# Last attention of a two-layer decoder: quarters of the probability turns moved between DMA and TensorE, and their copies joined

## The chip, the cores and the metric

The kernel runs on one core of a Trainium2 chip. The metric is the device time of one execution in microseconds, given as the median of several runs. The profile is of one execution, whose own time is given beside its span.

## The reference

The program is two decoder layers over 8 sequences of 128 tokens with 256 features. Only the cross attention of the second layer is touched by the change. It is quantised: q and k are rounded to 127 steps a row, the probabilities to 255 steps a row, and all 1,024 tokens attend to all 1,024 context rows, in 16 heads of 16 features.

```python
q = (x @ Wq + bq).reshape(1, B * N, H, hd)          # B*N = 1024 tokens, H = 16, hd = 16
kv = (cond @ Wkv + bkv).reshape(1, -1, 2, H, hd)
...
attn = jnp.einsum('bhqd,bhkd->bhqk', q, k)
attn = jax.nn.softmax(attn.astype(jnp.float32), axis=-1)
attn = _fq_unsigned(attn, axis=-1)                  # round(attn * 255 / rowmax), back by the same scale
out = jnp.einsum('bhqk,bhkd->bhqd', attn, v)
out = jnp.transpose(out, (0, 2, 1, 3)).reshape(B, N, C)
return out @ Wp + bp
```

## The kernel before

Every engine has a program of its own, written out by hand, and semaphores (`E_...`) tie them together. There is no scheduler: the order on each engine is the order of the code.

The last attention is 128 rounds, `n = 16 * t + h`, one for each block `t` of 128 tokens and each head `h`. A round goes through these steps:

1. `e_scores(n)` on TensorE: two products of 128x512 into two PSUM banks, one of three such pairs. It waits until the exponential of round n-3 has read the pair (`E_u`).
2. `e_max(n)` on VectorE (line 1698): the row maximum of 128x1024.
3. One small GpSimd instruction (line 470): the bias of the exponential.
4. The exponential on ScalarE (line 1271): 128x1024 from PSUM to `e_u[:, n % 4, :]`, 16-bit integers (the rounded probabilities), with the row sum. There are NU = 4 places in `e_u` and in `e_uT`.
5. The turn: the 128x1024 probabilities must be transposed, as eight blocks of 128x128, into `e_uT[:, n % 4]`. Before the change four blocks go through TensorE (`e_turn`, line 876) into half a bank, from which ScalarE (odd rounds, bank 7, line 329) or VectorE (even rounds, bank 6, line 331) copies them out; and the other four go by one DMA transpose that SyncE issues (line 373), SBUF to SBUF.
6. `e_values(n)` on TensorE: eight products with a moving operand of 16 columns. In TensorE's order it stands LAG = 3 rounds later, ahead of `e_turn(n+3)` and `e_scores(n+6)`.

SyncE's program in this stage is 128 times: wait for `E_u` of round n, wait for `E_oP` of round n-4 (its place in `e_uT` is free), issue the transpose. In front of its exponential of round n, ScalarE waits for `E_bi` (the bias), and, because the place in `e_u` must be free, for the turn of round n-4, by `E_uTP` (TensorE's part) and by `E_uD0` to `E_uD3` (the DMA's part, one semaphore for each place). After the rounds SyncE issues the first weight loads of the experts (line 367).

In the profile all tiles cut from one large SBUF tensor are called `ar`, and PSUM is `ps`. Line 494 is TensorE's helper `mm`, so scores and values both have that line and differ by shape: 128x512 bf16 and 128x16 f16.

Of the kernel before, what the change touches and what calls it, by code (L numbers as in the profile page):

```python
# [12 lines left out]
BF16 = mybir.dt.bfloat16  # L13
F16 = mybir.dt.float16
U16 = mybir.dt.uint16
U32 = mybir.dt.uint32
# [4 lines left out]
P = 128  # L21
NT = 8
# [50 lines left out]
def program(nc, x, ctx_in, w256, w64, wup, wfc, bcol, brow, cst, factors, experts, shdown, out):  # L73
    with ExitStack() as ctx:
# [5 lines left out]
        def S(name):  # L80

            if name not in sems:
                sems[name] = ctx.enter_context(nc.semaphore(name))
            return sems[name]
# [11 lines left out]
        idb = sb("idb", [P, P], BF16)  # L96
# [21 lines left out]
        def bank(i, n=1):  # L118
            return ps[:, i * BANK:(i + n) * BANK]
# [18 lines left out]
        def tok(t, n=1):  # L138
            return slice(t * P, (t + n) * P)
# [61 lines left out]
        NU = 4  # L201
# [3 lines left out]
        e_uT = take(NU * 1024, U16, "p (b k n) -> p b k n", b=NU, k=NT)  # L205
        e_q4 = take(4 * 1024, BF16, "p (b t h r d) -> p b t h r d", b=2, t=2, h=EH, r=4)
        e_u = e_q4.rearrange("p b t h r d -> p (b t h r d)").bitcast(U16).rearrange("p (b n) -> p b n", b=NU)
# [90 lines left out]
        block = ctx.enter_context(nc.Block())  # L298

        ON_PE = 4
        DMA_FROM = 0
        LAG = 3
        e_out = bank(6)[:, NT * P // 4:NT * P // 4 + 8 * ED]

        def turned_by(n):

            if n < DMA_FROM:
                return range(NT // 2), range(NT // 2, NT)
            return (range(0), range(ON_PE)) if n % 2 else (range(ON_PE), range(0))  # L310

        def carried(scalar, n):

            return sum(len(turned_by(m)[1 if scalar else 0]) > 0 for m in range(n))

        def e_turned(eng, n):

            scalar = eng is nc.scalar
            if len(turned_by(n)[1 if scalar else 0]) == 0:
                return  # L320
            eng.wait_ge(S("E_uTP"), 2 * n + 1 if scalar and n < DMA_FROM else 2 * n + 2)
            if n >= NU:
                eng.wait_ge(S("E_oP"), n - NU + 1)
            k = turned_by(n)[1 if scalar else 0]
            k = slice(k.start, k.stop)
            i = bank(7 if scalar else 6).bitcast(U32)[:, 0:P * (k.stop - k.start) // 2]
            o = e_uT[:, n % NU, k, :].rearrange("p k n -> p (k n)").bitcast(U32)
            if scalar:
                eng.activation(o, i, ACT.Copy).then_inc(S("E_uTs"), 1)  # L329
            else:  # L330
                eng.tensor_copy(o, i).then_inc(S("E_uT"), 1)  # L331

        @block.sync
        def _(sp):
            sp.dma_start(xs[:], x.rearrange("t p d -> p t d")).then_inc(S("x_in"), 16)
            sp.dma_start(cs[:], cst).then_inc(S("cst_in"), 16)
            sp.dma_start(ctxr, ctx_in.rearrange("t p d -> p t d")).then_inc(S("ctx_in"), 16)
            sp.dma_start(bc[:], bcol).then_inc(S("bc_in"), 16)
            n = W_COLS["bq"][0]  # L340
            sp.dma_start(W[:, :, 0:n], w256[:, :, 0:n]).then_inc(S("wA_in"), 16)
            sp.dma_start(br[:], brow.partition_broadcast(P)).then_inc(S("br_in"), 16)
            sp.wait_ge(S("ctxT"), 4)
            for s in range(2):
                for r in range(2):
                    sp.dma_start(
                        w64s[64 * s:64 * s + 64, :].rearrange("p (u j r c) -> p u j r c", u=2, j=4, r=2)[:, :, :, r, :],
                        w64[0:ROPE, :].rearrange("p (u r j s c) -> p u r j s c", u=2, r=2, j=4, s=2)[:, :, r, :, s, :]
                    ).then_inc(S("wA2_in"), 16)
                for u in range(2):  # L350
                    sp.dma_start(
                        a_bt[8 * s + 4 * u:8 * s + 4 * u + 4, :].rearrange("j (r c) -> j r c", r=2),
                        w64[ROPE:ROPE + 1, :].rearrange("o (u r j s c) -> (o u) j r s c", u=2, r=2, j=4, s=2)[u, :, :, s, :]
                    ).then_inc(S("wA2_in"), 16)
            sp.dma_start(wups, wup).then_inc(S("wA2_in"), 16)
            sp.dma_start(wfcs, wfc).then_inc(S("wA2_in"), 16)
            sp.dma_start(W[:, :, n:W_ALL], w256[:, :, n:W_ALL]).then_inc(S("wB_in"), 16)
            sp.dma_start(shd[:], shdown).then_inc(S("shd_in"), 16)
            sp.wait_ge(S("A_x"), NT)
            sp.dma_start(fac, factors).then_inc(S("fac_in"), 16)  # L360

            sp.wait_ge(S("E_k4T"), 8)
            sp.wait_ge(S("E_q4T"), NT)
            sp.wait_ge(S("E_v"), 2)
            def load(first, end):
                for i in range(first, end):
                    sp.dma_start(slots[i], experts[i]).then_inc(S(f"slot{i // 2}"), 16)

            for n in range(NT * EH):
                sp.wait_ge(S("E_u"), n + 1)  # L370
                if n >= NU:
                    sp.wait_ge(S("E_oP"), n - NU + 1)
                sp.dma_start_transpose(e_uT[:, n % NU, ON_PE:NT, :],
                                       e_u[:, n % NU, ON_PE * P:]).then_inc(S(f"E_uD{n % NU}"), 16)

            sp.wait_ge(S("E_wp"), 2)
            load(0, 5)
            sp.wait_ge(S("ln_row"), NT * LNS)
            h_rows = h_dram.rearrange("(t p) d -> p t d", p=P)
            sp.dma_start(h_rows[:, :, 0:D], hrow[:]).then_inc(S("h_out"), 16)  # L380
            load(5, EARLY)
            sp.wait_ge(S("F_wG"), 1)
            sp.dma_start(h_rows[:, :, D:D + NE], f_wG).then_inc(S("h_out"), 16)
            load(EARLY, SLOTS)
            for g in range(NG):

                for i in range(SLOTS + 2 * g, min(SLOTS + 2 * g + 2, NE // 2)):
                    if i % 2 == 0:
                        sp.wait_ge(S("F_yP"), g + 1)
                    sp.dma_start(slots[i % SLOTS], experts[i]).then_inc(S(f"slot{i % SLOTS // 2}"), 16)  # L390
            for t in range(NT):
                sp.wait_ge(S("F_x"), t // 2 + 1)
                sp.dma_start(out[t], xs[:, t, :]).then_inc(S("out"), 16)
            sp.wait_ge(S("out"), 16 * NT)
# [97 lines left out]
        def _(pe):  # L492
# [56 lines left out]
            for t in range(NT):  # L549
                i = mm(bank(t // 4)[:, tok(t % 4)], a_ckv[0:64, tok(t)], wups[0:64, 256:384])  # L550
# [316 lines left out]
                i.then_inc(S("E_S"), 1)  # L867

            def e_turn(n):
                pe.wait_ge(S("E_u"), n + 1)  # L870
                if n >= 1:
                    pe.wait_ge(S("E_uTs"), carried(True, n))
                    pe.wait_ge(S("E_uT"), carried(False, n))
                for ks, b in zip(turned_by(n)[::-1], (7, 6)):
                    for k in ks:
                        i = pe.transpose(bank(b).bitcast(BF16)[:, tok(k - ks[0])],  # L876
                                         e_u[:, n % NU, tok(k)].bitcast(BF16), idb[:])
                    if len(ks):
                        i.then_inc(S("E_uTP"), 1 if n < DMA_FROM else 2)

            def e_values(n):
                t, h = n // EH, n % EH
                pe.wait_ge(S("E_uTs"), carried(True, min(n + LAG, N)))
                pe.wait_ge(S("E_uT"), carried(False, min(n + LAG, N)))
                if n >= DMA_FROM:
                    pe.wait_ge(S(f"E_uD{n % NU}"), 16 * ((n - DMA_FROM) // NU + 1))
                if n % 8 == 0 and n > 0:
                    pe.wait_ge(S("E_o"), n // 8)
                for k in range(NT):
                    i = mm(e_out[:, ED * (h % 8):ED * (h % 8) + ED], e_uT[:, n % NU, k, :].bitcast(F16),  # L890
                           e_v[:, k, ED * h:ED * h + ED], k == 0, k == NT - 1)
                i.then_inc(S("E_oP"), 1)

            N = NT * EH
# [169 lines left out]
            for g in range(NG):  # L1064
                n = NT + g
# [21 lines left out]
        def _(act):  # L1087
# [176 lines left out]
            for n in range(NT * EH):  # L1264
                t, h = n // EH, n % EH
                act.wait_ge(S("E_bi"), n + 1)
                if n >= NU:
                    act.wait_ge(S("E_uTP"), 2 * (n - NU + 1))
                    if n >= DMA_FROM + NU:
                        act.wait_ge(S(f"E_uD{n % NU}"), 16 * ((n - DMA_FROM) // NU))  # L1270
                act.activation(e_u[:, n % NU, :], bank(2 * (n % 3), 2), ACT.Exp, bias=e_bi[:, n:n + 1],  # L1271
                               scale=e_sq[:, t, h:h + 1], accum_out=e_sum[:, n:n + 1]).then_inc(S("E_u"), 1)
                if n >= 1:
                    e_turned(act, n - 1)
# [684 lines left out]
```

## Time and profile before

| | us |
|---|---|
| median of 3 runs | 680.24 |
| lowest, highest | 676.97, 683.29 |
| the profiled execution | 676.77 |
| its span, first to last instruction | 675.0 |
| the last attention's rounds, first to last exponential | 332.5 to 514.7 |

The span is what the profile covers; 1.8 us of the execution lie around it. The engines' busy shares over the whole span are TensorE 81%, VectorE 72%, ScalarE 57% and GpSimd 20%. They average over stages with different limits, so the stage of the change has to be read by itself.

### The profile page before, as it was taken

Reading aid. Unit: us, or ns where it says so; the run is one execution under the profiler, and the core shown is the slowest. Engines: PE = TensorE matmul, PEld = TensorE weight load, DVE = VectorE, ACT = ScalarE, POOL = GpSimd, SP = SyncE. Lnnn points to the kernel's source line nnn. Section 1 sums busy time; section 2 is a strip of 40 time slices with the busy share of each in tenths; the row PEclk is TensorE's granted clock in tenths of the full one; section 3 lists DMA queues with packets and bytes.
Section 4 is the critical chain, followed back from the end, with each engine's and each line's share of the span. In section 5 each row is a group of like instructions: output and inputs, shape, how many; then the busy total and the mean of one; then the engine's idle time right before and its main releaser. Section 6 shows DMA issues by size and latency. Waiting matters only on the chain.

```text
span 675.0 us, 14526 instructions
## 1 busy us (share of the span) xinstructions
PE 546.4 (81%) x5621; PEld 340.4 (50%) x5621; DVE 488.6 (72%) x967; ACT 384.5 (57%) x720; POOL 132.5 (20%) x212
## 2 busy tenths in 40 slices
PE   3977889979799688967567777677776879899997
PEld 3333556646677464566333333334334744465555
DVE  4283554476668878788899999999994697654454
ACT  2235457725766474357699999999995332211110
POOL 1051123006100571003011111111110014311100
PEclk9998899999899988989699999999997899899999
DMA  6700000030000000000055455555566882799931
GB/s 219 262 1 1 1 1 1 2 124 2 1 3 3 2 0 1 0 1 1 16 91 92 95 95 90 92 95 95 96 95 182 299 321 85 299 376 407 418 157 63
DMA packets 84099, 70.67 MB, mean 105 GB/s; under 512 B 74048, under 2 KB 78656, under 8 KB 79552
## 3 DMA queue, kind: packets, MB, share of 16 engines
q1 hardware_dynamic: 83264, 67.12, 33.8%
q0 software_dynamic: 768, 2.62, 1.3%
q8 instruction: 46, 0.75, 0.5%
q14 instruction: 21, 0.17, 0.1%
HBM read 50.58 MB, written 2.36 MB: 78 GB/s over the span
## 4 chain that ended last, share of the span: by engine, by line
PE 50%; DVE 18%; issue 12%; ACT 9%; DMA 5%; POOL 4%; SPq 0%; ACTq 0%; DVEq 0%; POOLq 0%
PE ps L494 40%; ACT ar L1271 5%; DMA ar<-ar 4%; DVE ar L1698 3%; PE ps L502 3%; PE ps L589 2%; PE ps L876 2%; ACT ar L1089 2%; ACT ar L329 1%; POOL ar L415 1%; DMA ar<-in_ctx 1%; DVE ar L331 1%; DVE ar L1419 1%; PE ps L727 1%; PE ps L1000 1%
## 5 line engine op out<-in xcount | busy, mean ns | idle before, releaser
L494 PE MATMUL ps<-ar 128*128 128x16 f16 (+11 forms) x3932 | 330.2, 289 | 73.6 <-ACT ar L329 32.1
L494 PEld LDWEIGHTS ps<-ar 128*128 128x128 f16 (+5 forms) x3932 | 182.0, 126 | 194.9 <-issue 101.2
L1698 DVE TENSOR_REDUCE ar<-ps 128x1 f32<-128x1024 f32 x128 | 154.0, 1222 | 6.3 <-PE ps L494 4.7
L1271 ACT ACTIVATE ar<-ps,ar 128x1024 uint16<-128x1024 f32 x128 | 153.5, 1201 | 7.5 <-DMA ar<-ar 2.6
L1089 ACT ACTIVATE ar<-ps 128x512 f32<-128x512 f32 (+3 forms) x88 | 49.9, 604 | 38.4 <-PE ps L947 10.6
L470 POOL TENSOR_SCALAR ar<-ar 128x1 f32<-128x1 f32 x128 | 33.9, 265 | 170.7 <-DVE ar L1698 170.7
L1135 ACT ACTIVATE ar<-ps,ar 128x128 f32<-128x128 f32 x128 | 34.7, 382 | 39.7 <-DVE ar L1445 39.7
L876 PE MATMUL ps<-idb,ar 128*128 128x128 bf16 x512 | 49.8, 220 | 1.5 <-ACT ar L1271 1.5
L1445 DVE TENSOR_REDUCE ar<-ps 128x8 f32<-128x1024 f32 x16 | 19.6, 1225 | 40.6 <-PE ps L494 40.6
L1089 ACT ACTIVATE ar<-ps,pw 128x256 f32<-128x256 f32 x16 | 7.6, 473 | 60.7 <-PE ps L494 60.7
L486 POOL DMA_INDIRECT ar<-h_dram,toki x16 | 22.9, 1434 | 83.2 <-DVE pw L1833 56.8
L1200 ACT ACTIVATE ar<-ps 128x1024 f32<-128x1024 f32 x32 | 31.0, 1020 | 14.2 <-PE ps L494 14.2
L494 PE MATMUL ps<-hT,W 128*128 128x512 f32 (+1 forms) x80 | 35.6, 599 | 0.0
L1782 DVE COPY ar<-ps 128x256 f32<-128x256 f32 x16 | 6.8, 424 | 37.7 <-PE ps L947 37.7
L415 POOL TENSOR_TENSOR ar<-ar 128x512 f32<-128x512 f32 x16 | 20.3, 1270 | 67.2 <-DVE ar L1419 67.1
L876 PEld LDWEIGHTS ps<-idb,ar 128*128 128x128 bf16 x512 | 30.1, 97 | 3.8 <-ACT ar L1271 3.8
L494 PE MATMUL ps<-W,hT 128*128 128x256 f32 (+2 forms) x128 | 30.0, 383 | 0.0
L502 PE MATMUL ps<-cs,hrow 128*128 128x128 f32 x96 | 18.2, 370 | 11.4 <-DVE hrow L1350 8.5
L331 DVE COPY ar<-ps 128x256 uint32<-128x256 uint32 x64 | 26.2, 409 | 1.4 <-PE ps L876 1.4
L1419 DVE SCALAR_TENSOR_TENSOR ar<-ps,ar 128x512 f32<-128x512 f32 x32 | 22.1, 744 | 4.3 <-PE ps L494 3.9
L1271 ACT ACTIVATION_READ_ACCUMULATOR ar<-ps,ar 128x1 f32 x128 | 24.7, 193 | 0.0
L589 PE MATMUL ps<-cs,ar 128*128 128x128 f32 x128 | 18.0, 286 | 8.1 <-issue 6.4
(193 smaller groups left out, 757.2 us busy)
## 6 DMA issues: line engine op xcount, KB each, us to landing
ar<-in_experts SPq DMA_DIRECT2D x23, 1152.0 KB, 8.7
W<-in_experts SPq DMA_DIRECT2D x6, 1152.0 KB, 9.0
ctx_place<-in_experts SPq DMA_DIRECT2D x3, 1152.0 KB, 11.9
W<-in_w SPq DMA_DIRECT2D x1, 3264.0 KB, 11.4
ar<-in_factors SPq DMA_DIRECT2D x1, 2048.0 KB, 8.1
ar<-ar SPq DMA_TRANSPOSE x128, 2.4
xs<-in_x SPq DMA_DIRECT2D x1, 1024.0 KB, 5.5
ar<-in_ctx SPq DMA_DIRECT2D x1, 1024.0 KB, 8.4
```

Source lines behind the costliest of these rows:

```text
L331: eng.tensor_copy(o, i).then_inc(S("E_uT"), 1)
L470: pool.tensor_scalar(e_bi[:, n:n + 1], e_nm[:, n:n + 1], e_sq[:, t, h:h + 1], LN255, ALU.mult, ALU.add).then_inc(S("E_bi"), 1)
L494: return pe.matmul(o, l, r, start=start, stop=stop, **kw)
L502: i = pe.transpose(bank(first + 2 * c + k)[:, tok(t % 4)], src[:, t, k * P:(k + 1) * P], ident)
L589: i = pe.transpose(bank(g % 2)[:, tok(j)], a_p[:, b % 2, 4 * g + j, :], ident)
L876: i = pe.transpose(bank(b).bitcast(BF16)[:, tok(k - ks[0])], e_u[:, n % NU, tok(k)].bitcast(BF16), idb[:])
L1089: return act.activation(o, i, ACT.Copy, scale=scale).then_inc(S(n), 1)
L1135: i = act.activation(a_p[:, b % 2, h, :], bank(4 + g)[:, tok(j)], ACT.Exp, bias=a_nm[:, b, h:h + 1])
L1200: act.activation(b_e[:, n % 4, :, :], bank(2 * (n % 3), 2).rearrange("p (h n) -> p h n", h=8), ACT.Exp, scale=BD ** -0.5).then_inc(S("B_e" ...
L1271: act.activation(e_u[:, n % NU, :], bank(2 * (n % 3), 2), ACT.Exp, bias=e_bi[:, n:n + 1], scale=e_sq[:, t, h:h + 1], accum_out=e_sum[:, n: ...
L1419: dve.scalar_tensor_tensor(rows4(a_rt[:, p % 2, s, :]), rows4(bank(first + s)), a_qb[:, s, p % 8:p % 8 + 1], a_tb[:, tok(s)].unsqueeze(1). ...
L1698: dve.tensor_reduce(e_nm[:, n:n + 1], bank(2 * (n % 3), 2), AX.X, ALU.max, negate=True).then_inc(S("E_nm"), 1)
```

## The change

The rule by which a round is turned is changed. In three rounds of four (n % 4 = 0, 1, 2) all eight blocks go by one DMA transpose of 128x1024, and TensorE turns nothing. In the fourth (n % 4 = 3) all eight blocks go through TensorE into the whole of bank 7, SyncE issues nothing, and one copy of 128x512 32-bit words carries the bank out: by ScalarE if n % 8 = 3, by VectorE if n % 8 = 7. The waits follow from that: ScalarE's exponential waits for the DMA or for TensorE, not for both, and `e_values(n)` waits for the DMA only in the rounds that it turned.

```diff
-        ON_PE = 4
-        DMA_FROM = 0
         LAG = 3
-        def turned_by(n):
-
-            if n < DMA_FROM:
-                return range(NT // 2), range(NT // 2, NT)
-            return (range(0), range(ON_PE)) if n % 2 else (range(ON_PE), range(0))
+        def on_pe(n):
+
+            return range(NT) if n % 4 == 3 else range(0)
+
+        def turned(n):
+
+            return n // 4
...
         def carried(scalar, n):
 
-            return sum(len(turned_by(m)[1 if scalar else 0]) > 0 for m in range(n))
+            return sum(m % 8 == (3 if scalar else 7) for m in range(n))
...
-            if len(turned_by(n)[1 if scalar else 0]) == 0:
+            if n % 8 != (3 if scalar else 7):
                 return
-            eng.wait_ge(S("E_uTP"), 2 * n + 1 if scalar and n < DMA_FROM else 2 * n + 2)
+            eng.wait_ge(S("E_uTP"), turned(n + 1))
...
             for n in range(NT * EH):
+                if len(on_pe(n)):
+                    continue
                 sp.wait_ge(S("E_u"), n + 1)
                 if n >= NU:
                     sp.wait_ge(S("E_oP"), n - NU + 1)
-                sp.dma_start_transpose(e_uT[:, n % NU, ON_PE:NT, :],
-                                       e_u[:, n % NU, ON_PE * P:]).then_inc(S(f"E_uD{n % NU}"), 16)
+                sp.dma_start_transpose(e_uT[:, n % NU, :, :], e_u[:, n % NU, :]).then_inc(S(f"E_uD{n % NU}"), 16)
...
             def e_turn(n):
+                if len(on_pe(n)) == 0:
+                    return
                 pe.wait_ge(S("E_u"), n + 1)
-                if n >= 1:
-                    pe.wait_ge(S("E_uTs"), carried(True, n))
-                    pe.wait_ge(S("E_uT"), carried(False, n))
...
             def e_values(n):
                 t, h = n // EH, n % EH
-                pe.wait_ge(S("E_uTs"), carried(True, min(n + LAG, N)))
-                pe.wait_ge(S("E_uT"), carried(False, min(n + LAG, N)))
-                if n >= DMA_FROM:
-                    pe.wait_ge(S(f"E_uD{n % NU}"), 16 * ((n - DMA_FROM) // NU + 1))
+                pe.wait_ge(S("E_uTs"), carried(True, n + 1))
+                pe.wait_ge(S("E_uT"), carried(False, n + 1))
+                if len(on_pe(n)) == 0:
+                    pe.wait_ge(S(f"E_uD{n % NU}"), 16 * (n // NU + 1))
...
                 if n >= NU:
-                    act.wait_ge(S("E_uTP"), 2 * (n - NU + 1))
-                    if n >= DMA_FROM + NU:
-                        act.wait_ge(S(f"E_uD{n % NU}"), 16 * ((n - DMA_FROM) // NU))
+                    if len(on_pe(n)):
+                        act.wait_ge(S("E_uTP"), turned(n - NU + 1))
+                    else:
+                        act.wait_ge(S(f"E_uD{n % NU}"), 16 * (n // NU))
```

SyncE's program around the rounds, before and then after; a row gives what is written, what is read, the shape and the semaphores waited for.

```order
L360 DMA ar<-in_factors 128x4096 [waits A_x]
L373 DMA_TRANSPOSE ar<-ar 128x4x128 [waits E_v,E_u,E_q4T,E_k4T]
L373 DMA_TRANSPOSE ar<-ar 128x4x128 [waits E_u] x3
L373 DMA_TRANSPOSE ar<-ar 128x4x128 [waits E_oP,E_u] x124
L367 DMA ar<-in_experts 128x2304 [waits E_wp]
```

```order
L358 DMA ar<-in_factors 128x4096 [waits A_x]
L373 DMA_TRANSPOSE ar<-ar 128x8x128 [waits E_v,E_u,E_q4T,E_k4T]
L373 DMA_TRANSPOSE ar<-ar 128x8x128 [waits E_u] x2
L373 DMA_TRANSPOSE ar<-ar 128x8x128 [waits E_oP,E_u] x93
L365 DMA ar<-in_experts 128x2304 [waits E_wp]
```

The 128 transposes of four blocks have become 96 of eight, still one instruction each, at the same place in the queue.

TensorE's program, rounds 3 and the first half of 4, before (128x512 is a product of `e_scores`, 128x16 of `e_values`, line 876 is `e_turn`):

```order
L876 MATMUL ps<-idb,ar 128x128 [waits E_uT,E_uTs,E_u]
L876 MATMUL ps<-idb,ar 128x128 x3
L494 MATMUL ps<-ar 128x512 [waits E_u]
L494 MATMUL ps<-ar 128x512
L494 MATMUL ps<-ar 128x16 [waits E_uD0,E_uT,E_uTs]
L494 MATMUL ps<-ar 128x16 x7
L876 MATMUL ps<-idb,ar 128x128 [waits E_uT,E_uTs,E_u]
L876 MATMUL ps<-idb,ar 128x128 x3
```

The same place after:

```order
L493 MATMUL ps<-ar 128x16 [waits E_uD0,E_uT,E_uTs]
L493 MATMUL ps<-ar 128x16 x7
L875 MATMUL ps<-idb,ar 128x128 [waits E_uT,E_uTs,E_u]
L875 MATMUL ps<-idb,ar 128x128 x7
L493 MATMUL ps<-ar 128x512 [waits E_u]
L493 MATMUL ps<-ar 128x512
L493 MATMUL ps<-ar 128x16 [waits E_uD1,E_uT,E_uTs]
L493 MATMUL ps<-ar 128x16 x7
L493 MATMUL ps<-ar 128x512 [waits E_u]
L493 MATMUL ps<-ar 128x512
```

Four turning products of every round have become eight in every fourth; in the rounds between, the values are followed by the scores at once.

## Rows read from the trace of the kernel before

**Rows 1.** Busy time of each engine from the first exponential to SyncE's last transpose

```profile
core 0: us, PE busy (x) PEld busy (x) DVE busy (x) ACT busy (x) POOL busy (x), PEclk, DMA share, GB/s
332.50:516.10 183.60, 130.80 (x1769) 69.74 (x1770) 176.38 (x222) 176.85 (x320) 33.61 (x128) 0.98 0.53 93
```

**Rows 2.** SyncE's instructions in order of time: start, length, count

```profile
333.93 182.11 SPq L373 DMA_TRANSPOSE ar<-ar  x128
...
457.57 7.78 SPq L373 DMA_TRANSPOSE ar<-ar  x6
...
429.72 6.40 SPq L373 DMA_TRANSPOSE ar<-ar  x4
```

**Rows 3.** The transpose's line: duration of the issue, who waited, time to landing

```profile
L373 SPq DMA_TRANSPOSE ar<-ar x128: 1188/1219/2465, 333.9 to 514.9; - x128
...
  PE ps L494: 5.9, 5
  ACT ar L1271: 2.6, 4
...
DMA to landing us min/median/max: 2.4/2.4/4.4
```

**Rows 4.** SyncE's plain DMA issues of 2,048, 1,024 and 1,024 KB

```profile
144.67 0.33 SPq L360 DMA_DIRECT2D ar<-in_factors  x1
...
0.74 0.46 SPq L336 DMA_DIRECT2D xs<-in_x  x1
...
535.19 0.39 SPq L380 DMA_DIRECT2D h_dram<-hrow  x1
```

**Rows 5.** Busy time by stretch: the first issue (333.93 to 335.23) and its packets

```profile
333.93:335.20 1.27, 1.27 (x7) 0.64 (x8) 0.83 (x2) 1.27 (x3) 0.26 (x1) 0.50 0.00 0
335.20:335.96 0.76, 0.76 (x6) 0.54 (x5) 0.56 (x1) 0.76 (x1) 0.00 (x0) 0.50 0.84 172
335.96:336.50 0.54, 0.54 (x2) 0.00 (x0) 0.54 (x1) 0.53 (x3) 0.00 (x0) 0.50 0.01 1
```

**Rows 6.** Groups by line and shape, 300 to 560 us: busy us, mean ns, idle before

```profile
L1698 DVE TENSOR_REDUCE ar<-ps 128x1 f32<-128x1024 f32 x128 | 154.0, 1222 | 6.3 <-PE ps L494 4.7
L1271 ACT ACTIVATE ar<-ps,ar 128x1024 uint16<-128x1024 f32 x128 | 153.5, 1201 | 7.5 <-DMA ar<-ar 2.6 <-POOL ar L470 2.5
...
L876 PE MATMUL ps<-idb,ar 128*128 128x128 bf16 x512 | 49.8, 220 | 1.5 <-ACT ar L1271 1.5
...
L331 DVE COPY ar<-ps 128x256 uint32<-128x256 uint32 x64 | 26.2, 409 | 1.4 <-PE ps L876 1.4
...
L329 ACT ACTIVATE ar<-ps 128x256 uint32<-128x256 uint32 x64 | 24.0, 375 | 0.6 <-PE ps L876 0.6
...
L1366 DVE COPY hT<-ps 128x512 f32<-128x512 f32 x4 | 2.8, 688 | 1.6 <-PE ps L502 1.6
...
L1089 ACT ACTIVATE hT<-ps 128x512 f32<-128x512 f32 x4 | 2.4, 591 | 3.8 <-PE ps L502 3.8
```

**Rows 7.** All engines in order of time around one exponential

```profile
402.54 1.20 ACT L1271 ACTIVATE ar<-ps,ar 128x1024 uint16<-128x1024 f32 x1
402.56 0.27 PEld L494 LDWEIGHTS ps<-ar 128*128 128x128 f16 x8 [1.03 <-ACT ar L329]
402.56 0.36 PE L494 MATMUL ps<-ar 128*128 128x16 f16 x8 [0.54 <-ACT ar L329]
...
403.38 0.26 POOL L470 TENSOR_SCALAR ar<-ar 128x1 f32<-128x1 f32 x1 [0.88 <-DVE ar L1698]
...
403.64 0.19 ACT L1271 ACTIVATION_READ_ACCUMULATOR ar<-ps,ar 128x1 f32 x1
...
403.90 0.23 PEld L876 LDWEIGHTS ps<-idb,ar 128*128 128x128 bf16 x4
...
404.15 0.59 PE L494 MATMUL ps<-ar 128*128 128x512 bf16 x2
```

**Rows 8.** ScalarE in order of time beside the 6.40 us of Rows 2

```profile
430.72 1.20 ACT L1271 ACTIVATE ar<-ps,ar 128x1024 uint16<-128x1024 f32 x1
431.82 0.19 ACT L1271 ACTIVATION_READ_ACCUMULATOR ar<-ps,ar 128x1 f32 x1
432.93 1.20 ACT L1271 ACTIVATE ar<-ps,ar 128x1024 uint16<-128x1024 f32 x1 [0.92 <-DMA ar<-ar]
```

More of the change, by code:

```diff
@@ L298, in program @@
         block = ctx.enter_context(nc.Block())
-        ON_PE = 4
-        DMA_FROM = 0
         LAG = 3
         e_out = bank(6)[:, NT * P // 4:NT * P // 4 + 8 * ED]
-        def turned_by(n):
-            if n < DMA_FROM:
-                return range(NT // 2), range(NT // 2, NT)
-            return (range(0), range(ON_PE)) if n % 2 else (range(ON_PE), range(0))
+        def on_pe(n):
+            return range(NT) if n % 4 == 3 else range(0)
+        def turned(n):
+            return n // 4
         def carried(scalar, n):
-            return sum(len(turned_by(m)[1 if scalar else 0]) > 0 for m in range(n))
+            return sum(m % 8 == (3 if scalar else 7) for m in range(n))
         def e_turned(eng, n):
             scalar = eng is nc.scalar
-            if len(turned_by(n)[1 if scalar else 0]) == 0:
+            if n % 8 != (3 if scalar else 7):
                 return
-            eng.wait_ge(S("E_uTP"), 2 * n + 1 if scalar and n < DMA_FROM else 2 * n + 2)
+            eng.wait_ge(S("E_uTP"), turned(n + 1))
             if n >= NU:
                 eng.wait_ge(S("E_oP"), n - NU + 1)
[L324 to L327, printed above, removed]
+            i = bank(7).bitcast(U32)
+            o = e_uT[:, n % NU, :, :].rearrange("p k n -> p (k n)").bitcast(U32)
             if scalar:
@@ L869, in e_turn @@
             def e_turn(n):
+                if len(on_pe(n)) == 0:
+                    return
                 pe.wait_ge(S("E_u"), n + 1)
-                if n >= 1:
-                    pe.wait_ge(S("E_uTs"), carried(True, n))
-                    pe.wait_ge(S("E_uT"), carried(False, n))
[L874 to L879, printed above, removed]
+                pe.wait_ge(S("E_uTs"), carried(True, n))
+                pe.wait_ge(S("E_uT"), carried(False, n))
+                for k in on_pe(n):
+                    i = pe.transpose(bank(7).bitcast(BF16)[:, tok(k)],
+                                     e_u[:, n % NU, tok(k)].bitcast(BF16), idb[:])
+                i.then_inc(S("E_uTP"), 1)
             def e_values(n):
                 t, h = n // EH, n % EH
-                pe.wait_ge(S("E_uTs"), carried(True, min(n + LAG, N)))
-                pe.wait_ge(S("E_uT"), carried(False, min(n + LAG, N)))
-                if n >= DMA_FROM:
-                    pe.wait_ge(S(f"E_uD{n % NU}"), 16 * ((n - DMA_FROM) // NU + 1))
+                pe.wait_ge(S("E_uTs"), carried(True, n + 1))
+                pe.wait_ge(S("E_uT"), carried(False, n + 1))
+                if len(on_pe(n)) == 0:
+                    pe.wait_ge(S(f"E_uD{n % NU}"), 16 * (n // NU + 1))
                 if n % 8 == 0 and n > 0:
```

## The prediction

> **What bounds the kernel now.** I first looked at the busy time of the stage alone, since the change lies wholly within the 128 rounds [rows 1]. In 183.60 us VectorE is busy 176.38 and ScalarE 176.85; TensorE, with 130.80, has room. Read so far, the stage is bound by the two engines that scan PSUM, and the change takes work off both. Then I looked at the engine that has no busy share in that view, SyncE, in order of time. Its 128 transposes fill 182.11 us [rows 2]. One issue takes 1.219 us at the median and never under 1.188 [rows 3]. Six in a row take 7.78 us: 6 x 1.217 = 7.30, and 0.48 over five gaps, 0.09 each, a constant pitch of 1.31 us, with no wait in it [rows 2]. So 128 issues and 127 gaps are 156.0 + 11.8 = 167.8 of the 182.11 us. The other 14.3 us are waits and long issues; one of 2.465 us makes a piece of four last 6.40 where 5.15 would be usual [rows 2, 3]. Beside that piece ScalarE stands still for 0.92 us until a DMA lands [rows 8]. Three resources are thus within a tenth of each other: VectorE, ScalarE and SyncE's issuing. What matters is which one the change leaves as the slowest.
>
> **What the change takes off.** VectorE loses 64 copies of 0.409 us (26.2) and gets 16 of twice the width; a copy of 128x512 took 0.688 [rows 6], so 11.0. Net -15.2 us. ScalarE loses 24.0 us and gets 16 x 0.591 = 9.5: net -14.5 us. TensorE loses half of 49.8 us [rows 6]; nothing waits for that alone. Of VectorE's 176.38 and ScalarE's 176.85, some 161 and 162 remain, so by these two the stage would end 15 us earlier.
>
> **What it puts on SyncE.** 96 issues in place of 128, each of twice the size. No row shows a transpose of eight blocks, so its issue is bounded. Below: 1.22 us, if the length of an issue doesn't depend on size. That is how plain DMAs behave: 0.33 us for 2,048 KB, 0.46 and 0.39 for 1,024 KB [rows 4]. Above: 2.44 us, if everything doubles. Between them: a transpose carries the part that every issue carries, 0.33 to 0.46 us, and 0.76 to 0.89 us more for its four blocks, which doubles; the whole is then 1.98 to 2.10 us. The packets point to the same place. In the first issue, no packet moves until 1.27 us after the start, and then the flow lasts 0.76 us [rows 5]. If instructions hand out blocks at the pace at which packets later flow, 1.22 - 0.76 = 0.46 is fixed and eight blocks take 0.46 + 1.52 = 1.98. I take 2.02 us, because two ways of splitting the row meet there, and since a transpose's issue is three times as long as that of a plain DMA of eight times its bytes, something in it must grow with its pieces.
>
> The Trainium skill bears on this twice. 
>
> **The sum.** SyncE: 96 x (2.02 + 0.09) = 202.6 us. To it I add the 14.3 us of waits and long issues in proportion to the number of issues, 10.7; 213.3 us in place of 182.1, +31 us. The end of the stage goes with it, because values(126) needs the last DMA, and the loads of the experts stand in the same queue behind the transposes, so nothing hides it. VectorE's and ScalarE's 15 us are then worth nothing: they only wait longer.
>
> Where this turns is an issue of 1.70 us: 96 x (1.70 + 0.09) + 10.7 = 182.5. Below it the change doesn't lose, and below 1.5 us the other engines decide, with their 15 us.
>
> **The added and moved waits.** ScalarE's exponential n now waits for the DMA of n-4 only, with nothing of `E_uTP` beside it, and behind it in ScalarE's queue stand its copy and the next exponentials. A place is held from issue to landing: 2.4 us now [rows 3], and by the added issue time 3.2, or if the second half's packets come later too 4.0. Exponential and its sum take 1.29 [rows 7], so a place is ready again 4.5 to 5.3 us after its last issue started, and SyncE comes round to it after 213.3 / 32 = 6.7 us. 1.4 us are to spare, so this loop is not the bound. The loop through the scores: exponential 1.29, TensorE's start 0.07, two products 0.59 [rows 7], maximum 1.22 [rows 6], bias and gaps 0.45, sum 3.6 for three rounds, or 1.2 a round, and 0.5 more every fourth time for the eight turning products (four delayed the scores by 0.25 [rows 7]); against 1.67 a round by SyncE. Values(n-3) now stand behind a later landing, ahead of scores(n+3): 4.0 + 0.36 + 3.6 = 8.0 us for six rounds that take 10. The DMA engines, busy 0.53 of the stage, move 96 x 2 pieces in place of 128, 1.5 times as much in a stage 1.17 times as long: 0.68, no bound either. All of this costs nothing as long as SyncE is the slowest.
>
> **Rivals.** (a) An issue has a fixed length, as with plain DMAs [rows 4]. SyncE then needs 96 x 1.31 + 10.7 = 136.5 us and is out of it, the loops above stay under 1.3 us a round, and VectorE and ScalarE decide: -15 us, 662 of the profiled kind, 665 as a median. For it: rows 4. Against it: the 1.22 us itself, three times a plain issue. "Advanced Engine Details and Errata", X-Bar Transpose (TRN2), of the Trainium skill says that transpose DMAs are as fast as regular ones; that is this rival, if it held for the issue too. The trace disagrees for four blocks. (b) All of the issue doubles: 96 x (2.44 + 0.09) + 10.7 = 253.6, +71 us, 752. Against it is that some part, reading the instruction and its addresses, can't know the size. (c) The issue falls at the turning point, 1.6 to 1.8 us, and the time stays at 680. (d) The place loop breaks: if the landing of eight blocks needs over 5.4 us from its start (2.4 now, 4.4 at most [rows 3]), the exponential holds up SyncE; with long issues, as the 2.465 us one, repeated some 11 times and 1.2 us lost each, +13 us on top: 724.
>
> **How the numbers follow.** The forecast has an issue between 1.9 and 2.15 us, and of the 14.3 us between half and all: 191.0 + 7.2 = 198 to 215.0 + 14.3 = 229 us of stage, +16 to +47 us (696 to 727), most likely +31. The profiled execution's 676.8 becomes 708; it was 3.5 us under the median of 680.24, so the median becomes 711. Chances: the forecast 0.69, (a) 0.12, (b) 0.08, (c) 0.05, (d) 0.06. The range 690 to 753 holds the forecast, (b) and (d) and leaves out (a) and (c), 0.17. Faster by over 1% is (a), 0.12; within 1%, about what a measurement of this kernel can tell from no change, is (c), 0.05; slower is the rest, 0.83.
>
> **What the profile after would show.** Right: SyncE's transposes at a constant pitch of about 2.1 us, three to four rounds, filling some 213 us; VectorE and ScalarE both near 0.75 busy in the stage; exponentials that wait for the DMA. Wrong: issues of 1.2 us, SyncE with real gaps, VectorE at 0.97. Also wrong would be issues of 2.0 us with a stage that is longer than their sum: then a loop of places or values decides. TensorE's clock was 0.98 over the stage [rows 1]; should it be granted at half over long stretches after, scores and values cost more than I counted, which at 1.67 us a round would still fit.

## The result and the profile after

| | us |
|---|---|
| before, median of 11 runs | 680.24 (676.58 to 683.96) |
| after, median of 11 runs | 687.28 (683.21 to 689.04) |
| ratio after to before | 1.0084, 95% interval 1.0056 to 1.0113 |
| span of the profiled execution | 682.4 after, 675.0 before |

The changed kernel is 0.84% slower, some 6 us, where 711 us was forecast. The sign is that of the forecast, but the size is a fifth of it and lies outside its range.

First SyncE, on which the forecast rested; the rows answer to [rows 2, 3, 5] of before.

```profile
334.13 188.02 SPq L373 DMA_TRANSPOSE ar<-ar  x96
...
L373 SPq DMA_TRANSPOSE ar<-ar x96: 1231/1232/1870, 334.1 to 520.9; - x96
...
  PE ps L493: 18.0, 26
  ACT ar L1270: 6.7, 8
...
DMA to landing us min/median/max: 3.0/3.1/5.0
```

An issue of eight blocks takes 1.232 us, against 1.219 of four. 96 of them with 95 gaps of 0.09 are 127 us, and the stage lasts 188: SyncE has become idle for a third of it. What did grow is the landing (the time from the start of an issue until the data have arrived), from 2.4 to 3.1 us, at most 5.0. The packets of one transpose show why: after the issue at 352.96 they flow for 1.39 us with the DMA engines 0.98 busy, against 0.76 us for four blocks [rows 5].

```profile
354.12:355.51 1.39, 0.72 (x9) 0.35 (x7) 1.37 (x2) 1.39 (x3) 0.27 (x1) 0.50 0.98 189
355.52:356.10 0.58, 0.58 (x10) 0.30 (x8) 0.06 (x1) 0.58 (x3) 0.26 (x1) 0.50 0.00 0
```

Then the busy time of the stage, the answer to [rows 1]; columns as there.

```profile
332.50:522.20 189.70, 131.16 (x1477) 75.12 (x1501) 163.82 (x172) 165.98 (x272) 33.90 (x128) 0.80 0.77 133
```

VectorE and ScalarE have lost 12.6 and 10.9 us, 176.38 to 163.82 and 176.85 to 165.98, somewhat less than forecast. They now idle for 26 and 24 us. TensorE's granted clock is 0.80 where it was 0.98. The groups by line and shape, which answer to [rows 6], say what is waited for:

```profile
L1270 ACT ACTIVATE ar<-ps,ar 128x1024 uint16<-128x1024 f32 x128 | 153.2, 1201 | 24.2 <-POOL ar L469 17.1 <-DMA ar<-ar 6.7
L1697 DVE TENSOR_REDUCE ar<-ps 128x1 f32<-128x1024 f32 x128 | 151.2, 1219 | 23.9 <-PE ps L493 22.2
L493 PE MATMUL ps<-ar 128*128 128x512 bf16 x231 | 91.6, 479 | 33.8 <-ACT ar L1270 26.1 <-DMA ar<-ar 2.9 <-issue 2.1
L493 PE MATMUL ps<-ar 128*128 128x16 f16 x1024 | 46.6, 173 | 22.5 <-DMA ar<-ar 15.1 <-DVE hrow L1703 6.7 <-DVE ar L329 0.4
```

The maximum waits for the scores, 22.2 us in place of 4.7; the exponential waits for the bias, 17.1 in place of 2.5; the values wait for the DMA, 15.1 in this view. A product of the scores takes 479 ns at the mean, where the kernel before has 391:

```profile
L494 PE MATMUL ps<-ar 128*128 128x512 bf16 x256 | 78.5, 391 | 1.2 <-ACT ar L1089 1.2
```

No engine is busy throughout any more, which points to a loop as the bound: engines that wait for each other in a circle. One turned round and its successors in the chain of waits (start, length, what):

```profile
378.66 0.21 ACT ar L1270
378.87 0.05 issue
378.91 0.63 PE ps L875 x8
379.55 0.02 issue
379.57 0.69 DVE ar L329
380.26 1.14 DVE ar L1697
...
381.49 0.28 POOL ar L469
...
381.81 1.08 issue
382.89 0.46 ACT ar L1270 x2
...
384.07 1.39 ACT ar L1270 x3
385.47 0.02 issue
385.48 4.80 DMA ar<-ar
390.29 0.14 issue
390.42 0.34 PE ps L493 x8
```

From the end of the turned round's exponential (378.87) the chain runs over the eight turning products, VectorE's joined copy, the maximum, the bias and the exponential of three rounds later, and later over a DMA that took 4.80 us to land, with the values behind it. The rest of this document takes that chain apart.

### The profile page after: what moved, and what is told of

It is laid out like the page before. It is cut to its first block, busy times and chain, and to the rows that moved or that the text cites. A ratio compares the mean times of both kernels' runs of the same rounds, so it can differ in the third digit from the quotient of the medians.

```text
span 682.4 us, 13642 instructions
## 1 busy us (share of the span) xinstructions
PE 548.2 (80%) x5340; PEld 347.2 (51%) x5365; DVE 476.8 (70%) x919; ACT 373.7 (55%) x672; POOL 132.6 (19%) x212
## 4 chain that ended last, share of the span: by engine, by line
PE 51%; DVE 18%; issue 11%; DMA 8%; ACT 8%; POOL 4%; SPq 0%; DVEq 0%; ACTq 0%; POOLq 0%
PE ps L493 40%; DMA ar<-ar 7%; ACT ar L1270 4%; DVE ar L1697 4%; PE ps L501 3%; PE ps L588 2%; PE ps L875 2%; ACT ar L1087 2%; POOL ar L414 1%; DMA ar<-in_ctx 1%; DVE ar L1418 1%; PE ps L726 1%; DVE st L1335 1%; PE ps L944 1%; PE ps L998 1%
## 5 line engine op out<-in xcount | busy, mean ns | idle before, releaser
L493 PE MATMUL ps<-ar 128*128 128x16 f16 (+12 forms) x3907 | 325.1, 295 | 75.5 <-ACT ar L1270 26.1
L493 PEld LDWEIGHTS ps<-ar 128*128 128x128 f16 (+5 forms) x3932 | 188.7, 129 | 192.7 <-issue 113.9
L1697 DVE TENSOR_REDUCE ar<-ps 128x1 f32<-128x1024 f32 x128 | 151.2, 1219 | 23.9 <-PE ps L493 22.2
L1270 ACT ACTIVATE ar<-ps,ar 128x1024 uint16<-128x1024 f32 x128 | 153.2, 1201 | 24.2 <-POOL ar L469 17.1
L875 PE MATMUL ps<-idb,ar 128*128 128x128 bf16 x256 | 24.7, 253 | 4.9 <-ACT ar L1270 4.9
L1418 DVE SCALAR_TENSOR_TENSOR ar<-ps,ar 128x512 f32<-128x512 f32 x32 | 22.2, 745 | 4.3 <-PE ps L493 3.9
L493 PEld LDWEIGHTS ps<-hT,W 128*128 128x128 f32 (+1 forms) x80 | 14.6, 188 | 19.0 <-issue 18.7
L493 PEld LDWEIGHTS ps<-W,hT 128*128 128x128 f32 x128 | 21.4, 196 | 4.5 <-issue 0.7
## 6 DMA issues: line engine op xcount, KB each, us to landing
ctx_place<-in_experts SPq DMA_DIRECT2D x3, 1152.0 KB, 12.6
```

The costliest lines, as they stand in the source:

```text
L493: return pe.matmul(o, l, r, start=start, stop=stop, **kw)
L875: i = pe.transpose(bank(7).bitcast(BF16)[:, tok(k)], e_u[:, n % NU, tok(k)].bitcast(BF16), idb[:])
L1418: dve.scalar_tensor_tensor(rows4(a_rt[:, p % 2, s, :]), rows4(bank(first + s)), a_qb[:, s, p % 8:p % 8 + 1], a_tb[:, tok(s)].unsqueeze(1). ...
L1697: dve.tensor_reduce(e_nm[:, n:n + 1], bank(2 * (n % 3), 2), AX.X, ALU.max, negate=True).then_inc(S("E_nm"), 1)
```

## The experiments

Each was timed beside the kernel before on the same chip. Ratios are to the kernel before, whose median was 679 to 682 us; the changed kernel stands at 1.0084 on this scale.

| run | median us | ratio, 95% interval |
|---|---|---|
| onpe2 | 682.34 | 1.0013, 0.9986 to 1.0040 |
| lag4 | 685.64 | 1.0057, 1.0027 to 1.0087 |
| warm | 689.41 | 1.0116, 1.0074 to 1.0159 |
| lag4_warm | 691.69 | 1.0160, 1.0109 to 1.0212 |
| swap | 696.01 | 1.0276, 1.0226 to 1.0327 |
| scores_first | 699.59 | 1.0307, 1.0268 to 1.0346 |
| before_swap | 697.71 | 1.0296, 1.0249 to 1.0342 |
| two_copies | 686.54 | 1.0088, 1.0052 to 1.0123 |
| nu6 | 685.03 | 1.0070, 1.0043 to 1.0097 |
| nu6_lag4 | 675.61 | 0.9930, 0.9893 to 0.9966 |
| nu6_lag4_two | 674.93 | 0.9905, 0.9871 to 0.9940 |
| before_nu6_lag4 | 679.21 | 0.9955, 0.9926 to 0.9983 |
| one_in_eight | 674.53 | 0.9905, 0.9874 to 0.9937 |
| late_turn_4 | 681.15 | 1.0016, 0.9992 to 1.0041 |
| late_turn | 673.14 | 0.9859, 0.9812 to 0.9905 |
| late_turn_warm | 663.80 | 0.9758, 0.9723 to 0.9794 |

**onpe2: the DMA's larger share without the joined turns.** On the kernel before:

```diff
-        ON_PE = 4
+        ON_PE = 2
```

> The kernel before with two blocks of each round on TensorE and six on DMA, still 128 DMA issues: the same share on DMA as in the changed kernel, but evenly in each round, and copies of 128x128 words in place of 128x256. If the issue costs 1.22 us whatever the size, SyncE's queue remains nearly full, 168 of 182 us, and the time is that of the kernel before within 4 us, at best 6 us less. If SyncE's queue had not been a bound before, the copies' shorter time would give 8 us or more.

The time is that of the kernel before. VectorE and ScalarE got 9 and 8 us lighter over 332.5 to 516 (167.31 and 168.73 busy), which bought nothing. The issue of six blocks took 1.238 us:

```profile
L373 SPq DMA_TRANSPOSE ar<-ar x128: 1209/1238/2556, 333.9 to 518.2; - x128
...
DMA to landing us min/median/max: 2.7/2.8/4.7
```

With four, six and eight blocks at 1.219, 1.238 and 1.232 us, that the issue doesn't grow with size is measured three times. That SyncE's queue is what held this run is likely, 128 issues at 1.33 are 170 of 185.6 us, but TensorE's waits for the DMA rose too, from 5.9 to 15.8 us, and its granted clock fell to 0.84, so it isn't shown.

**lag4: the values one round later.**

```diff
-        LAG = 3
+        LAG = 4
```

> The changed kernel with the values one round later (LAG 4 in place of 3), so that a DMA has about 1.4 us more before TensorE stands behind it. Theory L (landing): the eight-block DMA lands 3.1 us after its issue in place of 2.4, and with the occasional long one TensorE waits for it ahead of the scores, in the changed kernel 26 times and 18.0 us; these waits go, and the time falls by 10 to 18 us, to 670 to 677. Theory C (clock): what makes a round long is the granted clock of TensorE, 0.74 to 0.85 in this stage against 0.93 to 1.00 before; the clock stays low and the time stays within 3 us of the changed kernel.

Next to nothing, 1.0057. TensorE's waits for the DMA fell from 18.0 to 4.6 us as they should. In their place ScalarE's waits for the DMA rose from 6.7 to 10.4 us, and SyncE waits, for the values of n-4, which with LAG 4 and four places come only one round before it needs them:

```profile
SPq L373 <- ACT ar L1270: 67.5, 61, 2.0
SPq L372 <- PE ps L493: 46.7, 30, 2.1
```

In the changed kernel the second row is 7.1 us, 18 times. The wait had moved, not gone.

**warm and lag4_warm: more products for TensorE.** Twelve products that nobody reads, in each four rounds; with the eight of the turned round that is twenty, where the kernel before has sixteen:

```diff
+                if n % 4 in (1, 2) and n > 4:
+                    pe.wait_ge(S("E_uTs"), carried(True, n))
+                    pe.wait_ge(S("E_uT"), carried(False, n))
+                    for k in range(6):
+                        pe.transpose(bank(7).bitcast(BF16)[:, tok(k)], idb[:], idb[:])
```

> The changed kernel with twelve added turning products of the identity in each four rounds (six each in the second and third), whose result nobody reads, so that TensorE makes as many products as before the change. Theory C: the granted clock returns to 0.95 or more in the stage, each pair of score products is back from about 0.8 to 0.6 us, and the time falls by 10 to 18 us to 670 to 677. Theory L: the clock rises but the DMA waits stay, and the time falls by at most 4 us.

> Both edits. If landing and clock each cost something, this one gets what both theories promise: about 662 to 668, the 15 us under the kernel before that VectorE's and ScalarE's shorter work allows. If only one counts, the time is that of the better of the two alone, within 3 us.

The granted clock rose, to 0.83, 0.93, 0.94 and 0.95 by quarters of the stage where it had been 0.74, 0.85, 0.83 and 0.76, and the time didn't fall. With LAG 4 it even rose, from 1.0057 to 1.0160. But the runs don't single out the clock: the added products take TensorE's time ahead of the next values and wait for the copies, and the waits for the DMA rose with them, TensorE's from 18.0 to 29.2 us and ScalarE's from 6.7 to 15.3. What they show is that these products give nothing back as long as landings come late; late_turn and late_turn_warm come back to the clock.

**swap, scores_first, before_swap: the turn out of the scores' way.**

```diff
-                e_turn(n)
                 if n + 3 < N:
                     e_scores(n + 3)
+                e_turn(n)
```

(swap and before_swap; in scores_first the scores of n+3 also stand ahead of the values of n-3)

> The changed kernel with one thing moved: in TensorE's order the turn of round n stands behind the scores of round n+3, not ahead of them. Theory T (turn in the loop): every fourth round its eight turning products, 0.62 to 1.01 us in one piece, stand between the exponential n and the scores n+3, so that round n+3 comes 4.3 to 5.0 us after n, and the next turned round only one exponential, 1.2 us, behind it: 5.5 to 6.2 us for four rounds, the 1.46 a round that is seen. With the turn behind the scores the same way is 3.8 + 1.2 = 5.0, so VectorE's 1.29 a round decides: 10 to 20 us less than the changed kernel, 667 to 677. Theory L (late landings in the chain): the turns don't matter, within 4 us of the changed kernel.

> The changed kernel with scores n+3 first, then values n-3, then the turn of n. If a late DMA costs because the values that wait for it stand ahead of the scores, this run gains what the move of the turn gains and the DMA waits too, 12 to 22 us under the changed kernel. Theory T alone: the same as the run with the turn moved, within 3 us.

> The kernel before with the same move: four turning products behind the scores. There SyncE's queue of 128 issues at 1.31 us and the copies decide, each within a few per cent, so by theory T next to nothing is gained: 0 to 3 us under the kernel before. If TensorE's order had been the bound there too, it would be 6 us or more.

All three are 2.8 to 3.1% slower than the kernel before, against every expectation. Who waits in the swap run shows what I had overlooked:

```profile
DVE ar L329 <- PE ps L875: 12.5, 14, 1.3
...
ACT ar L327 <- PE ps L875: 8.9, 11, 1.0
```

The copies stand in VectorE's and ScalarE's programs at a fixed place, VectorE's between the maximum n+2 and the maximum n+3. A turn that comes later makes them stand and wait, and everything behind them. There are two ways from the exponential n to that of n+3, over the scores and over the copy, and the turn is part of both. The kernel before has the same two: its copies waited 20.8 and 16.5 us after the same move. There the move puts 0.59 us of scores [rows 7] in front of the turn, 0.20 us a round in a loop of three rounds, and 20 us over 128 rounds are 0.16. By this estimate the loop over the copy had little to spare in the kernel before, with four blocks to a turn.

**two_copies: the joined copy taken apart.** Four blocks into bank 6 and four into bank 7, and each engine carries one half:

```diff
-            i = bank(7).bitcast(U32)
-            o = e_uT[:, n % NU, :, :].rearrange("p k n -> p (k n)").bitcast(U32)
+            i = bank(7 if scalar else 6).bitcast(U32)[:, 0:256]
+            o = e_uT[:, n % NU, 4 * scalar:4 * scalar + 4, :].rearrange("p k n -> p (k n)").bitcast(U32)
...
-                pe.wait_ge(S("E_uT"), carried(False, n + 1))
+                pe.wait_ge(S("E_uT"), carried(False, min(n + LAG, N)))
```

> The changed kernel, but the eight blocks of a turned round go four into bank 6 and four into bank 7, and VectorE and ScalarE carry one half each, 0.41 and 0.375 us, in place of one copy of 0.69 or 0.60 by one of them. Theory K (a joined copy stands in the way of one engine): with one round of run-ahead the engines can't even out over eight rounds, so a group with ScalarE's copy takes 4 x 1.19 + 0.60 = 5.4 us and one with VectorE's 4 x 1.15 + 0.69 + 0.48 = 5.8, 1.40 a round on the mean; with halves it is 5.2 and 1.30, and the time falls by 8 to 15 us from the changed kernel. Theory P (places and landings): 0 to 3 us.

No change: 1.0088. The last line of the edit is a wait that the kernel before has too; no wait of TensorE for VectorE's copy shows in the trace. The joined copy as such costs nothing that shows here.

**nu6, nu6_lag4, nu6_lag4_two: room for the landing.** `e_u` and `e_uT` get six places each; the room comes from moving `e_oT` into `hT`, which is idle then.

```diff
-        NU = 4
+        NU = 6
...
+        take((NU - 4) * 512)
+        e_u = ar[:, place[0] - NU * 512:place[0]].bitcast(U16).rearrange("p (b n) -> p b n", b=NU)
...
-        LAG = 3
+        LAG = 4
```

(the last two lines not in nu6; the third kernel has the split copy as well)

> The changed kernel with six places in e_u and e_uT in place of four, values still three rounds later. Theory P: a long landing (up to 5.0 us) then holds up neither ScalarE nor SyncE, only the values; the 8 waits of ScalarE for a DMA, 6.7 us, go, and up to 7 us of time with them. Theory K: no change within 3 us.

> Six places and values four rounds later: the landing of a DMA has 1.4 us more before TensorE and 2.8 more before ScalarE and SyncE. With four places LAG 4 made SyncE wait for the values, 1 us in every group, which took back what it gave. Theory P: all waits for landings go, 12 to 20 us less than the changed kernel, 667 to 675. Theory K: the joined copies remain, 1.40 a round, 680 to 684.

> All three: six places, LAG 4, halves of the copy on two engines. If both theories hold, only VectorE's and ScalarE's work is left, 1.29 to 1.32 a round, 165 to 170 us for the stage, and the time is 663 to 670, under the kernel before.

Places alone don't help, LAG alone didn't, both together take 1.5% off the changed kernel, some 10 us, and beat the kernel before. TensorE waits 5.5 us for the DMA in place of 18.0, ScalarE never, and SyncE has no wait of over 0.1 us for the values left. Room for late landings thus gives back more than the whole loss. Not all of it need be waits: the granted clock of the stage is 0.86 here, against 0.80. The split copy adds 0.25%, within the intervals.

What is left in nu6_lag4 is, first, the turned round's way. From one turn to the next, in order of time:

```profile
423.68 0.62 PE L884 MATMUL ps<-idb,ar 128*128 128x128 bf16 x8 [0.40 <-ACT ar L1279]
...
424.34 0.69 DVE L338 COPY ar<-ps 128x512 uint32<-128x512 uint32 x1
...
424.95 4.83 DVE L1706 TENSOR_REDUCE ar<-ps 128x1 f32<-128x1024 f32 x4
...
426.56 1.20 ACT L1279 ACTIVATE ar<-ps,ar 128x1024 uint16<-128x1024 f32 x1 [0.50 <-POOL ar L478]
427.75 1.19 ACT L1279 ACTIVATE ar<-ps,ar 128x1024 uint16<-128x1024 f32 x1
...
429.09 0.62 PE L884 MATMUL ps<-idb,ar 128*128 128x128 bf16 x8 [0.40 <-ACT ar L1279]
```

5.41 us for four rounds, 1.35 a round: turn, copy, maximum, bias and the exponential of three rounds later (begun at 426.56), and then the next exponential, which is already that of the next turned round. In this stretch no DMA is waited for.

It is one of the shorter ones: SyncE's issues span 178.9 us in this run, 5.6 us for four rounds at the mean. Here are the same stretch and its neighbours as windows, from the exponential of one turned round to that of the next (columns as in [rows 1]; the seventh entry is the granted clock):

```profile
416.26:422.34 6.08, 4.51 (x47) 2.82 (x48) 5.11 (x7) 5.39 (x11) 1.06 (x4) 0.72 0.66 131
422.34:427.75 5.41, 3.56 (x48) 2.29 (x48) 5.29 (x6) 4.91 (x10) 1.06 (x4) 1.00 0.69 132
427.75:432.99 5.24, 3.38 (x47) 2.15 (x48) 5.03 (x7) 5.24 (x11) 1.06 (x4) 1.00 0.73 137
```

The last differs from the middle one by its copy, which is ScalarE's. The first has ScalarE's copy too, but a granted clock of 0.72, and is 0.84 us longer. No DMA is waited for in it; its eight turning products take 1.03 us, where those at 423.68 took 0.62. The profiles have 31 such groups of four rounds each (in the kernel before, the same rounds):

| profile | groups at clock 1.00, mean us | groups below, mean us |
|---|---|---|
| before | 30, 5.70 | 1, 5.58 |
| changed | 13, 5.53 | 18, 6.22 |
| nu6_lag4 | 18, 5.35 | 13, 6.05 |
| late_turn | 22, 5.28 | 9, 5.86 |
| late_turn_warm | 30, 5.29 | 1, 5.96 |

What the changed kernel loses stands in its 18 groups below the full clock; the other 13 are shorter than those of the kernel before. Late landings and a low clock both stand behind the 18, and the table doesn't divide the loss between them.

**before_nu6_lag4: the same room for the kernel before.**

> The kernel before with six places and LAG 4. If late landings cost time only since the change, because 128 half transposes that land in 2.4 us never held up anything but SyncE's own full queue, this gives 0 to 3 us. If the kernel before suffered from landings as much as the changed one, it gives 6 us or more, and then what the change lost isn't told by landings.

0.9955, some 3 us, against some 10 for the changed kernel. The kernel before had a little of the same trouble, as the 5.9 and 2.6 us of [rows 3] say, and the change made it about three times as large.

**late_turn and late_turn_4: turn and copies out of both ways.** The turn stands behind the scores, as in swap, and the copies stand one round later too:

```diff
-                e_turned(dve, n)
+                if n >= 1:
+                    e_turned(dve, n - 1)
...
-                if n >= 1:
-                    e_turned(act, n - 1)
+                if n >= 2:
+                    e_turned(act, n - 2)
```

> On top of six places and LAG 4: the turn stands behind the scores of n+3 on TensorE, and the copies one round later, behind the maximum n+3 on VectorE and behind the exponential n+2 on ScalarE. With the turn moved alone the copies waited for it, and the time rose by 9 us from the changed kernel. Theory T (the turned round's way to its successor): with six places and LAG 4 four rounds take 5.41 us, of which 4.2 are exponential, eight turning products, scores or copy, maximum and bias, and 1.2 the next exponential; with turn and copy out of that way it is 3.7 + 1.2 = 4.9, the engines' 1.29 a round decide, and the time is 664 to 670, 6 to 11 us under six places and LAG 4. If the turn isn't what binds there, the time stays within 3 us of it.

> The changed kernel, four places and LAG 3, with turn and copies moved as in the late-turn kernel: the turn behind the scores of n+3, the copies one round later. If late landings and the turned round's way add up, this gives the 4 to 5 us that the move gave with six places, 680 to 684. If the landings hide what the move gives, as they come last in most groups, it stays within 3 us of the changed kernel.

Late_turn stands at 0.9859 and nu6_lag4 at 0.9930: 0.7%, 5 us, with intervals that overlap a little. On four places and LAG 3 the same move took the changed kernel from 1.0084 to 1.0016, where the intervals don't meet. So the move is worth some 5 us and doesn't hide behind the landings. That all of it is the length of the way isn't shown. TensorE's waits for the DMA fell with it, from 18.0 to 11.2 us on four places and from 5.5 to 0.8 on six. And by the table above the groups at the full clock became only 0.07 us shorter, 5.35 to 5.28, some 2 us over the stage; the rest came with the others, of which there are 9 in place of 13, at 5.86 us in place of 6.05. The forecast for late_turn was 664 to 670, and it is 673.

**one_in_eight: half as many turned rounds.** Over nu6_lag4:

```diff
-            return range(NT) if n % 4 == 3 else range(0)
+            return range(NT) if n % 8 == 7 else range(0)
```

with all copies on ScalarE.

> Six places and LAG 4, but TensorE turns one round in eight, ScalarE copies it, and the DMA turns the other seven (112 issues). Theory T: the long way is met half as often, 5.4 + 4 x 1.25 = 10.4 us for eight rounds, 1.30 a round, 668 to 672. Against it: seven transposes in a row take 7 x 1.38 = 9.7 us of the DMA engines, 93 to 95% of the time, so landings pile up; then 676 to 690.

0.9905, a tie with nu6_lag4. The DMA engines are at 0.92 to 1.04 of their time in the quarters of the stage, but TensorE waits only 6.8 us for a DMA, while its granted clock is down to 0.70 to 0.82. Which of the two holds this run isn't shown, and it tells nothing more of the turned round.

**late_turn_warm: the clock again.**

> The late-turn kernel with six places and LAG 4, and twelve added turning products of the identity in each four rounds, behind scores and turn. The granted clock was 0.80 to 0.96 in this stage. If the clock is what keeps it at 1.35 a round, it rises over 0.95 and the time falls by 3 to 6 us to 667 to 670. If the products cost what the clock gives, as in the changed kernel, it is the same within 2 us or slower.

This gave more than expected: 663.80, 0.9758, the fastest of all, 3.2% under the changed kernel on the scale of the ratios. The quarters of the stage in late_turn and in late_turn_warm, the seventh entry the granted clock, the eighth the DMA engines' share:

```profile
332.50:378.00 45.50, 32.33 (x342) 18.16 (x344) 41.49 (x43) 40.71 (x68) 8.81 (x33) 0.80 0.77 131
378.00:424.00 46.00, 31.43 (x409) 20.66 (x413) 43.49 (x47) 43.41 (x73) 8.91 (x34) 0.93 0.79 147
```

```profile
332.50:378.00 45.50, 34.93 (x447) 22.50 (x454) 42.44 (x44) 43.15 (x73) 9.12 (x35) 0.90 0.83 140
378.00:424.00 46.00, 35.17 (x510) 25.03 (x520) 44.42 (x50) 43.84 (x74) 9.17 (x35) 1.00 0.92 149
```

The clock goes from 0.80 and 0.93 to 0.90 and 1.00, and a product of the scores from 433 to 400 ns. The groups of four rounds at the full clock take what they took in late_turn, 5.29 and 5.28 us; there are 30 of them in place of 22, and that is the gain. Twelve added products that gave nothing in warm now save 1.0%. SyncE's 96 issues take 168.8 us here, where they took 188.0 in the changed kernel and 182.1 before; VectorE is busy 160.7 of the 170.5 us from 332.5 on.

## Why the prediction was wrong

- **What bounds the kernel before.** That VectorE, ScalarE and SyncE's queue are within a tenth of each other is what the rows say, and onpe2 fits it. But a fourth was missing from the list: the loop over turn, copy and maximum, which before_swap showed to be close as well.
- **What comes off VectorE and ScalarE.** Forecast 15.2 and 14.5 us. The copies by themselves shrank by 15.1 and 14.5, but the busy time, with windows that end with each stage, only by 12.6 and 10.9: an engine's records overlap in part, and their sum is more than its busy time.
- **The issue of eight blocks, 2.02 us: this is the step that failed.** It is 1.232. The lower bound of the range, that the length doesn't depend on size, as with plain DMAs [rows 4], was the right row. I set it aside because a transpose's issue is three times a plain one's, and read that excess as work done for each block. It is a fixed excess. The agreement of 0.46 + 0.76 us with the length of the packets' flow [rows 5] was a coincidence. Everything in the sum of +31 us hangs on this term: 96 issues at 1.232 and their gaps are 127 us, not 203. So that the change is slower at all, as forecast, is luck: the cause that was named isn't there, and another took its place.
- **The rival (a)** had this term right, and still missed by over 20 us, as it went on to say that VectorE and ScalarE would then decide at 1.29 a round. Of its two expected signs the real gaps on SyncE came, but VectorE was busy 0.86 of the stage, not 0.97. Only late_turn_warm, with 663.80 us, comes to the 665 of this rival. "Advanced Engine Details and Errata", X-Bar Transpose (TRN2), of the Trainium skill has transpose DMAs as fast as regular ones. An issue isn't, 1.23 against 0.33 to 0.46 us, but it was as independent of size, and what grew was the flow of packets.
- **The loops, "under 1.3 us a round".** I spread the eight turning products over four rounds, 0.5 us every fourth. But the way of one turned round ends at the exponential of three rounds later, and the next turned round comes one exponential after that; the long way is met in every group of four, not once in four loops. That is 4.2 + 1.2 = 5.4 us a group, 5.24 to 5.41 in nu6_lag4 at the full clock, and 6.08 where the clock was lower. Rival (a) would have missed by this step too.
- **The landing.** Between 3.2 and 4.0 us was forecast, 3.1 is the median. The maximum, 5.0 us, is what matters: with the exponential's 1.29 it is 6.3, and the same place is needed again after 188.0 / 32 = 5.9 us. I had looked at ScalarE's wait for a place and at the values with usual landings and at SyncE's pace of 6.7 us, and had counted 1.4 us to spare in the one and 2 us in the other. Rival (d), the place loop that breaks, was nearest to what happened, for a pace that never came.
- **TensorE's clock.** I said that half the clock would still fit. That was worked out for 1.67 us a round, which never came; at 1.4 it doesn't fit. The clock fell from 0.98 to 0.80, and the groups of four rounds below the full clock took 0.7 us more than the others. The forecast put this term at nothing.

What stays open: how the changed kernel's loss divides between late landings and the lower clock, as room for the landings raised the clock too. Then how much of the late landings is the flow of three transposes in a row (1.39 us each, at the pitch of 1.32 us of their issues) and how much the occasional long one, whose cause no run took away. Also whether SyncE's queue or the loop was the first bound of the kernel before.

## What to carry to other kernels

A cost that is paid once in four rounds must be laid along the way from that round to the next of its kind, not spread over the four. With little room between engines (here three PSUM pairs and four places) such ways can decide, though every engine is idle a tenth of the time, and a lower clock makes them longer: 5.24 us became 6.08. When a transfer is made larger, give it more places and more lag together, as one without the other only moves the wait; and when a piece of work is moved, move those who wait for it in their own queues too.

## What the runs showed of the hardware

- The issue of a DMA transpose on SyncE takes the same time for 128x512, 128x768 and 128x1024 16-bit elements: 1.219, 1.238 and 1.232 us. The landing grows: 2.4, 2.8 and 3.1 us.
- The packets of a 128x1024 transpose flowed for 1.39 us at 189 GB/s with the DMA engines 0.98 busy.
- With half as many turning products TensorE's granted clock in this stage was 0.80 (changed kernel) and 0.84 (onpe2), where it had been 0.98. Twelve added small products in each four rounds raised it from 0.89 (late_turn) to 0.97 (late_turn_warm). What that is worth depended on the rest: nothing in warm, where landings came late, 1.0% in late_turn_warm, where they didn't.
